# Pairwise field products: couples of fields over the whole batch, and all gathers in one row

## The chip, the cores and the metric

The kernel runs on one core of a Trainium2 chip. Its time is the device time of one execution in microseconds (us). All data are 32-bit floats, the indices 32-bit integers.

## The reference

For each of 512 rows, 40 indices pick one 64-element vector from each of 40 tables. For each of the 780 pairs of fields i < j a 64x64 matrix of its own turns the vector of i, and the result's scalar product with the vector of j is one number. These 780 numbers and 16 dense ones go through three layers.

```
e = stack([tbl_f[ids[:, f]] for f in range(40)], axis=1)      # 512 x 40 x 64
p, q = e[:, rowidx], e[:, colidx]                              # the 780 pairs i < j
z = einsum('bie,fie,bif->bi', p, param, q)                     # 512 x 780
h = concatenate([z, dense_ctx], axis=1)                        # 512 x 796
h = maximum(h @ W_top1 + b_top1, 0)                            # 796 x 512
h = maximum(h @ W_top2 + b_top2, 0)                            # 512 x 256
y = h @ W_top3                                                 # 256 x 1
```

## The kernel before, in words

The batch lies as 4 blocks of 128 rows. Two fields 2k and 2k+1 make a **couple**; there are 20, and the work goes from couple 19, which has the fewest later fields, to couple 0. Two **passes** (PASSES) go over the couples, each with 2 blocks of the batch, so that each couple comes twice.

For a couple, TensorE turns the gathered vectors of both fields (turn_x, L348), ScalarE copies the result to xT (L533), and field 2k then lies in rows 0 to 63 of the TensorE array, field 2k+1 in rows 64 to 127. The couple's matrices come from HBM as w, one load a couple and pass (load, L286), which waits until the couple three before has been used.

A **unit** is up to 1024 columns: one field i, one block (or two) of the batch, and up to 16 later fields j. TensorE multiplies xT by w into one of three PSUM tiles of two banks (fill, L425; one call is 2 weight loads and 2 matmuls in the trace); where two units of a couple's halves follow each other, their calls are interleaved, so that both row halves of the array work. VectorE multiplies the PSUM tile by the vectors of the fields j (L511) into a ring in SBUF. Sums over 64 elements give entries of z, in one of four ways, dealt out by share_units from the table SHARES: VectorE alone (L497, ring prod_v); ScalarE, one accumulating copy per sum (L556, ring prod_s); GpSimd adds the halves (L333, ring prod_h) and VectorE sums the rest; or TensorE adds eighths by 16 matmuls with the identity (sum_unit, L404) and VectorE sums the rest. The table's lines are (from unit, ScalarE's, TensorE's, GpSimd's share); VectorE has what is left.

The gathers are indirect DMAs on GpSimd's queue, one for a field and a block, 128 rows of 256 bytes each (gather, L317). The 80 of the first pass come first; the 80 of the second are placed between GpSimd's halvings from unit 44 on (GATHER_FROM). GpSimd runs its program in order, and its first halving is unit 50 or later, so the first few gathers of the second pass follow the 80 at once. A couple's turn waits for its own gathers.

One PSUM bank (abank) serves everything else in a fixed order (place, bank_at): turns, the transposes of z in groups of 128 columns (turn_group, L357), and the layers (fill_abank, L378). TensorE fills it, ScalarE empties it. Layers of the first pass run inside the second; those of the second run at the end, with its first-layer parts ("part") added in by VectorE (L519).

Of the kernel before, what the change touches and what calls it, by code (L numbers as in the profile page):

```python
# [12 lines left out]


PASSES = 2
# [17 lines left out]
TURN_BACK = 6  # L33

GATHER_FROM, GATHER_STEP = 44, 1.6


SHARES = [(0, 0.22, 0.2, 0.0), (50, 0.2, 0.16, 0.35), (176, 0.16, 0.16, 0.6)]


def cut_units(N, E, BB):

    units, couples = [], []
    per = BB // PASSES
    for s in range(PASSES):
        at_z = 0  # L50
        for k in range(N // 2 - 1, -1, -1):
            couples.append({"s": s, "k": k, "first": len(units)})
            chunks = []
            for half in (0, 1):
                i = 2 * k + half
                j, mine = i + 1, []
                while j < N:
                    n = min(2 * BANK // E, N - j)
                    mine.append((half, i, j, n))
                    j += n  # L60
                chunks.append(mine)
            for t in range(max(len(c) for c in chunks)):
                now = [c[t] for c in chunks if t < len(c)]
                at = {}
                for half, i, j, n in now:
                    at[half] = at_z
                    at_z += n
                for c in range(s * per, (s + 1) * per):
                    for half, i, j, n in now:
                        two = per > 1 and n * E <= BANK  # L70
                        if two and (c - s * per) % 2:
                            continue
                        units.append({"s": s, "q": len(couples) - 1, "half": half, "i": i, "j": j, "n": n, "c": c,
                                      "blocks": 2 if two else 1, "w": (j - 2 * k - 1 - half) * E, "z": at[half],
                                      "cols": n * E * (2 if two else 1)})
            couples[-1]["end"] = len(units)
    return units, couples


def pair_order(N, E, BB):  # L80

    units, _ = cut_units(N, E, BB)
    order = {}
    for d in units:
        if d["s"] == 0:
            for q in range(d["n"]):
                order[d["z"] + q] = (d["i"], d["j"] + q)
    return [order[at] for at in range(len(order))]


def share_units(units, E):
# [19 lines left out]
def pairwise_tower_kernel(nc, dense_ctx, ids, tables, param, W_top1, b_top1, W_top2, b_top2, W_top3, out):  # L111
# [3 lines left out]
    PER = BB // PASSES  # L115
    COUPLES = N // 2
# [7 lines left out]
    assert 2 * E == P and B % (P * PASSES) == 0 and N % 2 == 0  # L124

    units, couples = cut_units(N, E, BB)
    NU, NQ = len(units), len(couples)
    share_units(units, E)
# [10 lines left out]
    def group_end(s, g):  # L139
        return max(u for u in range(NU) if units[u]["s"] == s and units[u]["z"] + DC < (g + 1) * P)  # L140

    def width(q):
        return (N - 1 - 2 * couples[q]["k"]) * E
# [13 lines left out]
    for q in range(1, NQ):  # L157
        back = 0 if q < COUPLES // 2 else TURN_BACK
        place(max(couples[q]["first"] - back, couples[q - 1]["first"] + (1 if back else 0)), ("x", q, 0))
    LATE = []  # L160
    for s in range(PASSES):
        at = 0
        for g in range(G):
            at = max(at, group_end(s, g) + 8)
            if s + 1 == PASSES and at >= NU - 8:
                LATE.append(g)
            else:
# [457 lines left out]
```

## Time and profile before

| | |
|---|---|
| time of three runs | 588.84, 597.94, 601.91 us; median 597.94 |
| profiled execution | 594.01 us, of it 592.2 us span |
| VectorE busy | 345.5 us (58%) |
| TensorE matmuls busy | 419.0 us (71%) |
| GpSimd busy | 237.3 us (40%) |
| ScalarE busy | 174.7 us (29%) |
| indirect DMAs | 160, 2.4 us each from issue to landing |

The span is the time from the first to the last instruction of the program. A wait is put down to the engine or DMA whose semaphore event came last by the trace; "remote" or "an unknown queue" means that the trace shows no event close enough that could have ended it, and "issue" that the engine waited for nothing that the trace shows. TensorE's clock is granted by a throttle and given as a share of 2.4 GHz.

### The profile page before, as it was taken

To read this page: it belongs to the slowest core of one execution; us is meant where nothing else is said; L and a number is where in the kernel's file an instruction comes from. 1 tells how busy PE (TensorE), PEld (TensorE's weight loads), DVE (VectorE), ACT (ScalarE), POOL (GpSimd) and SP (SyncE) were. 2 spreads that over 40 slices of the span, in tenths; PEclk is the share of its full clock that TensorE was granted. 3 is DMA by queue.
4 is the path that set the end of the run, shared out by engine and by line. 5 is a ranking of instruction groups with operands and counts; after the bars stand their busy time and mean duration, and the time that the engine had idled before them with its cause. 6 is when DMAs were issued, how large, how long until landed. Compare 5 with 4: busy or idle time off the path is not lost.

```text
span 592.2 us, 5930 instructions
## 1 busy us (share of the span) xinstructions
PE 419.0 (71%) x1756; PEld 234.4 (40%) x1756; DVE 345.5 (58%) x420; ACT 174.7 (29%) x1271; POOL 237.3 (40%) x240
## 2 busy tenths in 40 slices
PE   0440002067979988989887798677888998868878
PEld 0230001043645545544443465355434544434454
DVE  0201000067799986797859346335778989866920
ACT  1102000024353542344315313313343443242211
POOL 6777777200000365355535343233446344432400
PEclk9999999578899997797959689888899999988986
DMA  6312111022122222230001312112222222200000
GB/s 191 86 27 55 27 26 26 13 72 89 53 89 92 76 85 88 93 99 11 15 16 36 86 41 89 51 59 65 70 74 81 75 78 83 86 2 0 0 1 0
DMA packets 13755, 34.11 MB, mean 58 GB/s; under 512 B 4991, under 2 KB 6271, under 8 KB 12700
## 3 DMA queue, kind: packets, MB, share of 16 engines
q1 hardware_dynamic: 8604, 28.49, 14.5%
q0 software_dynamic: 5120, 5.25, 3.9%
q8 instruction: 14, 0.23, 0.2%
q14 instruction: 17, 0.14, 0.1%
HBM read 33.73 MB, written 0.00 MB: 57 GB/s over the span
## 4 chain that ended last, share of the span: by engine, by line
PE 46%; DVE 19%; another core or an unknown queue 14%; issue 10%; ACT 9%; DMA 1%; POOL 1%; DVEq 0%; ACTq 0%
PE upsum L434 26%; PE vbank L413 10%; ACT prod_s L556 8%; DVE prod_h L511 6%; DVE z L497 6%; PE abank L374 4%; DVE prod_s L511 4%; DVE prod_v L511 3%; PE upsum L374 1%; PE abank L353 1%; DMA emb<-tbl,rows_id 1%; PE upsum L472 1%; ACT xT L533 1%; PE abank L368 1%
## 5 line engine op out<-in xcount | busy, mean ns | idle before, releaser
L434 PE MATMUL upsum<-w,xT 64*128 64x512 f32 (+6 forms) x920 | 267.3, 607 | 120.1 <-issue 65.7
L556 ACT ACTIVATE prod_s<-prod_s 128x64 f32<-128x64 f32 x599 | 143.7, 241 | 229.3 <-DVE prod_s L511 206.5
L434 PEld LDWEIGHTS upsum<-w,xT 64*128 64x128 f32 x920 | 110.3, 205 | 239.2 <-issue 139.5
L333 POOL TENSOR_TENSOR prod_h<-prod_h 128x512 f32<-128x512 f32 (+8 forms) x74 | 84.9, 1148 | 278.0 <-DVE prod_h L511 277.8
L319 POOL DMA_INDIRECT emb<-tbl,rows_id x160 | 151.7, 948 | 43.6 <-issue 37.8
L511 DVE TENSOR_TENSOR prod_h<-upsum,emb 128x1024 f32<-128x1024 f32 (+9 forms) x110 | 120.0, 1097 | 66.7 <-PE upsum L434 60.1
L511 DVE TENSOR_TENSOR prod_v<-upsum,emb 128x1024 f32<-128x1024 f32 (+10 forms) x76 | 74.8, 990 | 127.2 <-remote 79.7
L556 ACT ACTIVATION_READ_ACCUMULATOR prod_s<-prod_s 128x1 f32 x599 | 112.0, 187 | 1.6 <-issue 1.6
L413 PEld LDWEIGHTS vbank<-prod_h,ident 128*128 128x128 f32 x576 | 80.9, 225 | 29.5 <-issue 16.9
L413 PE MATMUL vbank<-prod_h,ident 128*128 128x128 f32 (+6 forms) x576 | 87.9, 316 | 3.5 <-DVE prod_h L511 3.2
L497 DVE TENSOR_REDUCE z<-prod_v 128x16 f32<-128x1024 f32 (+10 forms) x76 | 74.5, 981 | 0.0
L511 DVE TENSOR_TENSOR prod_s<-upsum,emb 128x1024 f32<-128x1024 f32 (+8 forms) x44 | 46.5, 1058 | 26.4 <-PE upsum L434 21.9
L533 ACT ACTIVATE xT<-abank 128x256 f32<-128x256 f32 x40 | 14.8, 371 | 118.1 <-remote 66.8
L497 DVE TENSOR_REDUCE z<-prod_h 128x16 f32<-128x512 f32 (+8 forms) x74 | 45.7, 617 | 0.0
L353 PE MATMUL abank<-ident,emb 128*128 128x128 f32 x80 | 19.5, 331 | 24.5 <-DMA emb<-tbl,rows_id 15.9
L374 PE MATMUL abank<-zT,w 128*128 128x256 f32 (+1 forms) x96 | 26.6, 429 | 10.4 <-ACT xT L533 8.4
L374 PEld LDWEIGHTS abank<-zT,w 128*128 128x128 f32 (+1 forms) x96 | 19.5, 213 | 17.8 <-issue 15.0
L353 PEld LDWEIGHTS abank<-ident,emb 128*128 128x128 f32 x80 | 9.4, 160 | 41.9 <-issue 37.2
L368 PE MATMUL abank<-ident,z 128*128 128x128 f32 (+1 forms) x28 | 6.4, 317 | 12.2 <-ACT xT L533 10.9
L519 DVE TENSOR_TENSOR h<-upsum,h 128x256 f32<-128x256 f32 x4 | 1.7, 423 | 15.5 <-PE upsum L374 15.5
L497 DVE TENSOR_REDUCE z<-vbank 128x16 f32<-128x128 f32 (+6 forms) x36 | 9.6, 266 | 1.9 <-PE vbank L413 1.9
L368 PEld LDWEIGHTS abank<-ident,z 128*128 128x128 f32 (+1 forms) x28 | 3.0, 144 | 17.5 <-issue 17.5
(25 smaller groups left out, 49.6 us busy)
## 6 DMA issues: line engine op xcount, KB each, us to landing
emb<-tbl,rows_id POOLq DMA_INDIRECT x160, 2.4
w<-param SPq DMA_DIRECT2D x2, 1248.0 KB
w<-param SPq DMA_DIRECT2D x2, 1184.0 KB
w<-param SPq DMA_DIRECT2D x2, 1120.0 KB
w<-param SPq DMA_DIRECT2D x2, 1056.0 KB
w<-param SPq DMA_DIRECT2D x2, 992.0 KB
w<-param SPq DMA_DIRECT2D x2, 928.0 KB
w<-param SPq DMA_DIRECT2D x2, 864.0 KB
```

The lines of the kernel that those rows point to most:

```text
L319: pool.indirect_dma_start(emb[:, c, f, :], None, tables[f], bass.IndirectOffsetOnAxis(ap=rows_id[:, c, f:f + 1].bitcast(U32), axis=0),).th ...
L333: pool.tensor_tensor(p[:, :, 0, :], p[:, :, 0, :], p[:, :, 1, :], ALU.add).then_inc(halved, 1)
L353: last = pe.transpose(abank[:, c * P:(c + 1) * P], emb[:, s * PER + c, 2 * k:2 * k + 2, :].rearrange("p i e -> p (i e)"), ident[:])
L368: last = pe.transpose(abank[0:rows_of(g), c * P:(c + 1) * P], z[:, s * PER + c, g * P:g * P + rows_of(g)], ident[:])
L374: last = pe.matmul(to, w1[0:rows_of(g), g, m * P:(m + 1) * P], zT[0:rows_of(g), s, g, :], start=(g == groups[0]), stop=(g == groups[-1]))
L413: last = pe.matmul(to, ident[:], v[:, k, :, :], start=(k == 0), stop=(k == SUMS - 1))
L434: last = pe.matmul(upsum[u % U_TILES][:, bank, 0:hi - lo], xT[rows, d["q"] % X_SLOTS, (c % PER) * P:(c % PER + 1) * P], w[rows, d["q"] % W ...
L472: last = pe.matmul(upsum[2][:, n, 0:PB], w2[:, m, n * P:(n + 1) * P], h1[:, s, m, :], start=(m == 0), stop=(m == M1 - 1))
L497: dve.tensor_reduce(z_view(u), v, AX_X, ALU.add).then_inc(reduced, 1)
L511: dve.tensor_tensor(to, u_view(u), f, ALU.mult).then_inc(multiplied, 1)
L533: act.activation(xT[:, q % X_SLOTS, :], abank[:, 0:PB], ACT.Copy).then_inc(abank_free, 1)
L556: last = act.activation(ring[:, at:at + E], ring[:, at:at + E], ACT.Copy, accum_out=z[:, d["c"] + r, DC + d["z"] + q:DC + d["z"] + q + 1])
```

## The change

Each couple comes once, for all 4 blocks of the batch; only couple 0 (LAST_COUPLES) comes twice, with 2 blocks each time, so there are 21 stretches in place of 40. A unit now holds both fields of the couple: bank 0 has field 2k, bank 1 field 2k+1, and both are multiplied by the same fields j, up to 8 of them, which VectorE reads by a broadcast. A unit takes 4, 2 or 1 blocks of the batch, as many as fit a bank. The pair (2k, 2k+1) itself is a small unit of one row half. param is laid out to match. The gathers run in the order of the couples, 8 for each, all before any other work of GpSimd (GATHER_FIRST is 20, the number of couples, so gather_at stays empty). SHARES changes: the first 20 units are VectorE's alone, and GpSimd has halvings from unit 120 on. The first-layer parts of both batch halves are computed before couple 0 and added back by a matmul with the identity; VectorE's addition at the end is gone. The loop over units on TensorE has no pairs of units any more.

```diff
-TURN_BACK = 6
-
-GATHER_FROM, GATHER_STEP = 44, 1.6
-
-
-SHARES = [(0, 0.22, 0.2, 0.0), (50, 0.2, 0.16, 0.35), (176, 0.16, 0.16, 0.6)]
+TURN_FROM, TURN_BACK = 8, 8
+
+GATHER_FIRST, GATHER_BACK = 20, 20
+
+LAST_COUPLES = 1
+
+
+SHARES = [(0, 0.0, 0.0, 0.0), (20, 0.36, 0.14, 0.0), (120, 0.36, 0.14, 0.5)]
...
+    units, stretches = [], []
+    most = BANK // E
+    parts = [(range(N // 2 - 1, LAST_COUPLES - 1, -1), [(0, BB)]),
+             (range(LAST_COUPLES - 1, -1, -1), [(c, BB // 2) for c in range(0, BB, BB // 2)])]
+    at_z = 0
+    chunks = {}
+    for couples, sets in parts:
+        for k in couples:
+            chunks[k] = [{"k": k, "j": 2 * k + 1, "n": 1, "halves": 1, "w": 0, "z": at_z}]
+            at_z += 1
+            for j in range(2 * k + 2, N, most):
+                n = min(most, N - j)
+                chunks[k].append({"k": k, "j": j, "n": n, "halves": 2, "w": (j - 2 * k - 1) * E, "z": at_z})
+                at_z += 2 * n
+        for first, count in sets:
+            for k in couples:
+                stretches.append({"k": k, "c": first, "count": count, "first": len(units)})
+                for chunk in chunks[k]:
+                    blocks = [b for b in (4, 2, 1) if b <= count and b * chunk["n"] <= most][0]
+                    for c in range(first, first + count, blocks):
+                        units.append(dict(chunk, q=len(stretches) - 1, c=c, blocks=blocks,
+                                          cols=chunk["halves"] * blocks * chunk["n"] * E))
+                stretches[-1]["end"] = len(units)
+    return units, stretches
...
+        if d["halves"] == 1:
+            may = ["scalar"] if "scalar" in may else ["vector"]
...
+    LAST = min(u for u in range(NU) if units[u]["k"] < LAST_COUPLES)
+    EARLY = sum(1 for g in range(G) if group_end(0, g) < LAST)
+    LATE = list(range(EARLY, G))
...
+        at = stretches[q]["first"]
+        if q >= TURN_FROM:
+            at = max(at - TURN_BACK, stretches[max(0, q - X_SLOTS + 1)]["first"] + 1)
+        place(at, ("x", q, 0))
+    at = [0, 0]
+    for g in range(EARLY):
+        for s in range(HALVES):
+            at[s] = place(max(at[s], group_end(s, g) + 8), ("group", s, g))
+    after = max(at)
+    for s in range(HALVES):
+        for m in range(0, M1, 2):
+            after = place(after, ("part", s, m))
+    assert after < group_end(0, G - 1)
+    after = 0
+    for g in LATE:
+        after = place(max(after, group_end(0, g) + H_LAG + 2), ("group", 0, g))
+    for m in range(0, M1, 2):
+        after = place(after, ("layer1", 0, m))
+    after = place(after, ("layer2", 0, 0))
+    place(after, ("layer3", 0, 0))
...
-    gathers = [(q, f, c) for q in range(NQ) for f in (2 * couples[q]["k"] + 1, 2 * couples[q]["k"])
-               for c in range(couples[q]["s"] * PER, (couples[q]["s"] + 1) * PER)]
-    early = N * PER
+    couples = [q for q in range(NQ) if stretches[q]["k"] not in [x["k"] for x in stretches[:q]]]
     gather_at = {}
-    for n in range(early, len(gathers)):
-        gather_at.setdefault(min(int(GATHER_FROM + (n - early) * GATHER_STEP), NU - 1), []).append(n)
+    for q in couples[GATHER_FIRST:]:
+        gather_at.setdefault(max(stretches[q]["first"] - TURN_BACK - GATHER_BACK, 0), []).append(stretches[q]["k"])
...
-            def gather(n):
-                q, f, c = gathers[n]
-                pool.indirect_dma_start(
-                    emb[:, c, f, :], None, tables[f],
-                    bass.IndirectOffsetOnAxis(ap=rows_id[:, c, f:f + 1].bitcast(U32), axis=0),
-                ).then_inc(gathered[q], 16)
-
-            for n in range(early):
-                gather(n)
+            def gather(k):
+                for f in (2 * k + 1, 2 * k):
+                    for c in range(BB):
+                        pool.indirect_dma_start(
+                            emb[:, c, f, :], None, tables[f],
+                            bass.IndirectOffsetOnAxis(ap=rows_id[:, c, f:f + 1].bitcast(U32), axis=0),
+                        ).then_inc(gathered[k], 16)
+
+            for q in couples[:GATHER_FIRST]:
+                gather(stretches[q]["k"])
...
+                d = stretches[q]
+                pe.wait_ge(gathered[d["k"]], 16 * 2 * BB)
                 take_abank()
-                for c in range(PER):
+                for c in range(d["count"]):
...
+            def layer1_late(to, s, m):
+
+                pe.matmul(to, ident[:], h1[:, s, m, :], start=True, stop=False)
+                for g in LATE:
                     last = pe.matmul(to, w1[0:rows_of(g), g, m * P:(m + 1) * P], zT[0:rows_of(g), s, g, :],
-                                     start=(g == groups[0]), stop=(g == groups[-1]))
+                                     start=False, stop=(g == LATE[-1]))
...
+            for u in range(NU):
                 d = units[u]
-                if u == couples[d["q"]]["first"]:
-                    pe.wait_ge(abank_free, bank_count[("x", d["q"], 0)])
-                    pe.wait_ge(w_in[d["q"] % W_SLOTS], 16 * (d["q"] // W_SLOTS + 1))
+                for what, s, m in bank_at.get(u, []):
+                    fill_abank(what, s, m)
+                q = d["q"]
+                if u == stretches[q]["first"]:
+                    pe.wait_ge(abank_free, bank_count[("x", q, 0)])
+                    pe.wait_ge(w_in[q % W_SLOTS], 16 * (q // W_SLOTS + 1))
                 if u >= U_TILES:
 
                     pe.wait_ge(multiplied, u - U_TILES + 1)
-
-            def fill(u, bank):
-                d = units[u]
-                rows = slice(d["half"] * E, (d["half"] + 1) * E)
-                if d["blocks"] == 2:
-                    c, lo, hi = d["c"] + bank, 0, d["n"] * E
-                else:
-                    c, lo, hi = d["c"], bank * BANK, min((bank + 1) * BANK, d["cols"])
-                last = None
-                if hi > lo:
-                    last = pe.matmul(upsum[u % U_TILES][:, bank, 0:hi - lo],
-                                     xT[rows, d["q"] % X_SLOTS, (c % PER) * P:(c % PER + 1) * P],
-                                     w[rows, d["q"] % W_SLOTS, d["w"] + lo:d["w"] + hi], start=True, stop=True)
-                if bank == (1 if d["cols"] > BANK or d["blocks"] == 2 else 0):
-                    last.then_inc(u_ready, 1)
-
-            turn_x(0)
-            u = 0
-            while u < NU:
-
-                both = (u + 1 < NU and units[u + 1]["q"] == units[u]["q"] and units[u + 1]["half"] != units[u]["half"])
-                now = [u, u + 1] if both else [u]
-                for v in now:
-                    for what, s, m in bank_at.get(v, []):
-                        fill_abank(what, s, m)
-                for bank in (0, 1):
-                    for v in now:
-                        if bank == 0:
-                            begin(v)
-                        fill(v, bank)
-                for v in now:
-                    if v in sum_at:
-                        sum_unit(sum_at[v])
-                u += len(now)
+                n = d["n"] * E
+                for c in range(d["blocks"]):
+                    at = (d["c"] + c - stretches[q]["c"]) * P
+
+                    for h in range(d["halves"]):
+                        rows = slice(h * E, (h + 1) * E)
+                        last = pe.matmul(upsum[u % U_TILES][:, h, c * n:(c + 1) * n], xT[rows, q % X_SLOTS, at:at + P],
+                                         w[rows, q % W_SLOTS, d["w"]:d["w"] + n], start=True, stop=True)
+                last.then_inc(u_ready, 1)
+                if u in sum_at:
+                    sum_unit(sum_at[u])
...
+                if d["blocks"] == 1 or d["halves"] == 1:
+
+                    f = emb[:, d["c"]:d["c"] + d["blocks"], d["j"]:d["j"] + d["n"], :].rearrange("p c j f -> p c (j f)")
+                    f = f.broadcast_to([P, d["halves"] * d["blocks"], d["n"] * E])
+                    to = ring.rearrange("p (h q) -> p h q", q=d["n"] * E)
+                    by = upsum[u % U_TILES][:, 0:d["halves"], 0:d["blocks"] * d["n"] * E]
+                    if d["halves"] == 1:
+                        by = by[:, 0, :].rearrange("p (c q) -> p c q", c=d["blocks"])
                 else:
-                    to, f = ring, f[:, 0, :]
-                dve.tensor_tensor(to, u_view(u), f, ALU.mult).then_inc(multiplied, 1)
+                    f = emb[:, d["c"]:d["c"] + d["blocks"], d["j"]:d["j"] + d["n"], :].rearrange("p c (h j) f -> p h c (j f)", h=1)
+                    f = f.broadcast_to([P, 2, d["blocks"], d["n"] * E])
+                    to = by_field(u, ring)
+                    by = upsum[u % U_TILES][:, :, 0:d["blocks"] * d["n"] * E].rearrange("p h (c q) -> p h c q", c=d["blocks"])
+                dve.tensor_tensor(to, by, f, ALU.mult).then_inc(multiplied, 1)
...
-            for m in range(M1):
-                dve.wait_ge(l1_done, m + 1)
-                dve.tensor_tensor(h1[:, s, m, :], upsum[m // 2][:, m % 2, 0:PB], h1[:, s, m, :], ALU.add).then_inc(h1_sum, 1)
...
-                act.wait_ge(h1_sum, m + 1)
-                act.activation(h1[:, s, m, :], h1[:, s, m, :], ACT.Relu).then_inc(h1_ready, 1)
+                act.wait_ge(l1_done, m + 1)
+                act.activation(h1[:, s, m, :], upsum[m // 2][:, m % 2, 0:PB], ACT.Relu).then_inc(h1_ready, 1)
...
-                part[half, :, j - i - 1, :] = by_e[:, pair(i, j), :]
+                part[half, :, j - 2 * k - 1, :] = by_e[:, pair(i, j), :]
```

## Rows read from the trace of the kernel before

**Rows 1.** The page: busy engines and transfers in 40 slices of 14.8 us.

```profile
PE   0440002067979988989887798677888998868878
DVE  0201000067799986797859346335778989866920
POOL 6777777200000365355535343233446344432400
PEclk9999999578899997797959689888899999988986
```

**Rows 2.** Timeline of GpSimd, the first row of gathers: start us, us, instruction [idle before].

```profile
3.15 1.10 POOL L319 DMA_INDIRECT emb<-tbl,rows_id  x1 [1.69 <-DMA rows_id<-ids]
4.56 0.94 POOL L319 DMA_INDIRECT emb<-tbl,rows_id  x1 [0.30 <-issue]
...
22.05 0.94 POOL L319 DMA_INDIRECT emb<-tbl,rows_id  x1 [0.30 <-issue]
...
108.19 0.94 POOL L319 DMA_INDIRECT emb<-tbl,rows_id  x1 [0.30 <-issue]
```

**Rows 3.** Timeline of TensorE, VectorE and ScalarE beside that row of gathers.

```profile
29.61 3.35 PE L434 MATMUL upsum<-w,xT 64*128 64x448 f32 x8 [4.36 <-issue]
...
32.89 3.67 PE L413 MATMUL vbank<-prod_h,ident 128*128 128x64 f32 x16
...
36.36 0.63 PE L353 MATMUL abank<-ident,emb 128*128 128x128 f32 x2
...
45.98 0.96 DVE L511 TENSOR_TENSOR prod_s<-upsum,emb 128x768 f32<-128x768 f32 x1 [4.43 <-remote]
...
96.44 0.38 ACT L533 ACTIVATE xT<-abank 128x256 f32<-128x256 f32 x1 [41.90 <-remote]
...
96.88 3.87 PE L434 MATMUL upsum<-w,xT 64*128 64x512 f32 x12 [59.88 <-issue]
...
113.25 0.76 DVE L511 TENSOR_TENSOR prod_v<-upsum,emb 128x576 f32<-128x576 f32 x1 [65.32 <-remote]
...
118.79 1.22 DVE L511 TENSOR_TENSOR prod_h<-upsum,emb 128x1024 f32<-128x1024 f32 x1 [4.65 <-remote]
...
121.66 0.76 DVE L511 TENSOR_TENSOR prod_v<-upsum,emb 128x576 f32<-128x576 f32 x1 [0.99 <-remote]
```

**Rows 4.** Timeline of TensorE just behind it: the same kinds of work.

```profile
122.13 2.71 PE L434 MATMUL upsum<-w,xT 64*128 64x512 f32 x8 [21.01 <-ACT xT L533]
124.77 3.22 PE L413 MATMUL vbank<-prod_h,ident 128*128 128x128 f32 x16
```

**Rows 5.** Windows: us, busy time of each engine (instructions), granted clock, DMA share, GB/s.

```profile
60.00:90.00 30.00, 0.00 (x0) 0.00 (x0) 0.00 (x0) 0.00 (x0) 22.68 (x25) 1.00 0.12 26
...
200.00:250.00 50.00, 46.05 (x181) 24.75 (x179) 39.95 (x47) 19.09 (x149) 26.38 (x26) 0.86 0.27 91
```

**Rows 6.** Windows of VectorE's products alone (L511): us, busy (instructions), clock, DMA share, GB/s.

```profile
150.00:300.00 150.00, 86.68 (x82) 0.92 0.21 70
425.00:550.00 125.00, 74.51 (x69) 0.96 0.17 58
122.00:562.60 440.60, 230.15 (x220) 0.90 0.19 62
```

**Rows 7.** Groups of instructions by line and shape: busy us, mean ns | idle before.

```profile
L511 DVE TENSOR_TENSOR prod_v<-upsum,emb 128x1024 f32<-128x1024 f32 x34 | 41.4, 1217 | 13.8 <-PE upsum L434 13.8
L497 DVE TENSOR_REDUCE z<-prod_v 128x16 f32<-128x1024 f32 x34 | 41.1, 1209 | 0.0
L497 DVE TENSOR_REDUCE z<-prod_h 128x16 f32<-128x512 f32 x50 | 33.8, 675 | 0.0
L497 DVE TENSOR_REDUCE z<-vbank 128x16 f32<-128x128 f32 x24 | 6.8, 282 | 1.9 <-PE vbank L413 1.9
L556 ACT ACTIVATE prod_s<-prod_s 128x64 f32<-128x64 f32 x599 | 143.7, 241 | 229.3 <-DVE prod_s L511 206.5 <-issue 20.0 <-DVE prod_v L511 2.9
L333 POOL TENSOR_TENSOR prod_h<-prod_h 128x512 f32<-128x512 f32 x50 | 63.2, 1265 | 219.9 <-DVE prod_h L511 219.8
L511 DVE TENSOR_TENSOR prod_v<-upsum,emb 128x256 f32<-128x256 f32 x1 | 0.4, 413 | 0.0
```

**Rows 8.** Timeline of the end: start us, us, instruction [idle before].

```profile
562.65 0.95 DVE L511 TENSOR_TENSOR prod_v<-upsum,emb 128x768 f32<-128x768 f32 x1
...
572.13 0.41 PE L368 MATMUL abank<-ident,z 128*128 128x128 f32 x2 [0.66 <-ACT h L541]
...
573.95 8.87 PE L374 MATMUL upsum<-zT,w 128*128 128x256 f32 x16 [0.46 <-ACT zT L539]
...
582.74 6.33 PE L472 MATMUL upsum<-h,w 128*128 128x256 f32 x16
```

More of the change, by code:

```diff
@@ L30 @@
 SUMS = 8
-TURN_BACK = 6
-GATHER_FROM, GATHER_STEP = 44, 1.6
-SHARES = [(0, 0.22, 0.2, 0.0), (50, 0.2, 0.16, 0.35), (176, 0.16, 0.16, 0.6)]
+TURN_FROM, TURN_BACK = 8, 8
+GATHER_FIRST, GATHER_BACK = 20, 20
+LAST_COUPLES = 1
+SHARES = [(0, 0.0, 0.0, 0.0), (20, 0.36, 0.14, 0.0), (120, 0.36, 0.14, 0.5)]
 def cut_units(N, E, BB):
[L47 to L77, printed above, removed]
@@ L123, in pairwise_tower_kernel @@
     PB = PER * P
[L124 to L128, printed above, removed]
+    assert 2 * E == P and BB == 4 and B == BANK and N % 2 == 0 and M1 % 2 == 0 and M2 == 2
+    units, stretches = cut_units(N, E, BB)
+    NU, NQ = len(units), len(stretches)
+    share_units(units)
     def done_by(engine, u):
@@ L139, in group_end @@
     def group_end(s, g):
-        return max(u for u in range(NU) if units[u]["s"] == s and units[u]["z"] + DC < (g + 1) * P)
+        return max(u for u in range(NU) if units[u]["c"] < (s + 1) * PER and units[u]["c"] + units[u]["blocks"] > s * PER
+                   and units[u]["z"] + DC < (g + 1) * P)
     def width(q):
-        return (N - 1 - 2 * couples[q]["k"]) * E
+        return (N - 1 - 2 * stretches[q]["k"]) * E
+    LAST = min(u for u in range(NU) if units[u]["k"] < LAST_COUPLES)
+    EARLY = sum(1 for g in range(G) if group_end(0, g) < LAST)
+    LATE = list(range(EARLY, G))
     bank_at = {}
@@ L157, in pairwise_tower_kernel @@
     for q in range(1, NQ):
[L158 to L166, printed above, removed]
-            else:
-                at = place(at, ("group", s, g))
-        if s + 1 < PASSES:
-            for m in range(M1):
-                at = place(at + 3, ("layer1", s, m))
-            at += 4
-            for m in range(M2):
-                at = place(at + 4, ("layer2", s, m))
-            place(at + 6, ("layer3", s, 0))
-        else:
-            assert LATE and LATE[0] > 0
-            for m in range(M1):
-                at = place(at, ("part", s, m))
+        at = stretches[q]["first"]
[18 more added lines that the diff above has]
+    place(after, ("layer3", 0, 0))
     bank_order = [("x", 0, 0)] + [e for u in range(NU + 1) for e in bank_at.get(u, [])]
     bank_count = {e: n + 1 for n, e in enumerate(bank_order)}
-    EVENTS = len(bank_order)
     sum_at = {u + T_LAG: u for u in range(NU) if units[u]["by"] == "tensor"}
@@ L235, in pairwise_tower_kernel @@
         dense_in = sem("dense_in")
-        gathered = [sem(f"gathered{q}") for q in range(NQ)]
+        gathered = [sem(f"gathered{k}") for k in range(N // 2)]
         w_in = [sem(f"w_in{t}") for t in range(W_SLOTS)]
@@ L287, in load @@
                 if q >= W_SLOTS:
-                    sp.wait_ge(u_ready, couples[q - W_SLOTS]["end"])
-                k = couples[q]["k"]
-                at = sum(N - 1 - 2 * x for x in range(COUPLES - 1, k, -1)) * E
+                    sp.wait_ge(u_ready, stretches[q - W_SLOTS]["end"])
+                at = sum(N - 1 - 2 * x for x in range(N // 2 - 1, stretches[q]["k"], -1)) * E
                 sp.dma_start(w[:, q % W_SLOTS, 0:width(q)], param[:, at:at + width(q)]).then_inc(w_in[q % W_SLOTS], 16)
@@ L337, in _ @@
             pe.wait_ge(ident_ready, 1)
-            sums = [0]
             events = [0]
```

118 lines of the change are left out of this document (53 added, 65 removed).

## The prediction, on record before the changed kernel was run

> **What bounds the kernel now.** I read the slices of the page first, then the timeline of the first 125 us, the windows, and last the groups by shape. The slices [rows 1] show a hole: from about 45 us to 105 us TensorE and VectorE do next to nothing, while GpSimd is two thirds busy. Behind it both run at seven to nine tenths until the end. So there are two stages with different limits, and the change touches both.
>
> The first stage. GpSimd issues gathers one every 1.25 us from 3.15 us on; the last of the row starts at 108.19 us. That is 85 of them ((108.19 - 4.56) / 1.2485 = 83, and two), the 80 of the first pass and the five that stand ahead of the first halving [rows 2]. The fields of the first couples are there early, the sixteenth gather starts at 22.05 us. Yet TensorE crawls. Follow its own work through what waits for it [rows 3]. Eight weight-load-and-matmul pairs of two units start at 29.61; the first unit needs six, the second two more. Then come 16 pairs of a sum and two of a turn, in program order. VectorE's product of the second unit starts at 45.98, ScalarE's copy of the turn at 96.44: 50.46 us for 18 pairs, 2.80 us each, though the modelled times of these matmuls are 3.67 and 0.63 us. The next three units give 16.37 us for six pairs (96.88 to 113.25) and 5.54 us for two (to 118.79), 2.73 and 2.77 each. The third unit, four pairs more, is there 2.87 us later: the crawl ended between, at about 119.5 us. "Remote" in these rows means that the trace names no releaser; the engine that was late is TensorE. Just behind it eight such pairs take some 2.7 us together and 16 some 3.2 us [rows 4], a tenth.
>
> The clock is not it: 1.00, the 2.4 GHz level, was granted from 60 to 90 us, where nothing ran but gathers, and the transfers were 26 GB/s. Nor is it gathers as such: from 200 to 250 us GpSimd puts them between its halvings and TensorE is busy 46 of 50 us [rows 5]. What the crawl goes with is the unbroken row of gathers, plus a lag of 10.4 us (109.1 to 119.5).
>
> The second stage. VectorE's products alone took 230.15 us of 440.6 us (122 to 562.6): the stage is 1.91 times as long as its products. In its dense stretches, 150 to 300 and 425 to 550 us, it is 275 / 161.2 = 1.71 times [rows 6]; between lie the layers of the first pass and the narrow couples of the second.
>
> **The change, part by part.**
>
> *Gathers in one row.* All 160 stand ahead of GpSimd's first halving: the last starts at 4.56 + 158 x 1.2485 = 201.8 us and is issued by 202.8. If the crawl goes with the row, it ends at 213 us (same lag) or 222 (a lag that grows with the row, 10.4 x 160/85 = 19.6). I take 217.8. TensorE starts couple 1 when 16 gathers have landed, at about 24.6 us, as now, and does (217.8 - 24.6) / 2.8 = 69 pairs. A couple's turn is 4 pairs now (4 blocks), its single unit 8, a chunk unit 4 calls at least. Couple 1 (counted from the first): 4 + 8 + 16 = 28; couple 2: 4 + 8 + 2 x 8 = 28; 13 are left for couple 3, its turn, its single and half a unit. Done by then: 256 + (256 + 1024) + (256 + 2048) + 256 = 4096 columns, 4 of 195 times 1024. No sums of TensorE or ScalarE lie in these units (share 0 before unit 20); a sum would cost 45 us there.
>
> *The rest, 191 x 1024 columns.* Products: 191 x 1.217 = 232.4 us [rows 7], and some 2 us because 18 singles of 256 columns take 0.413 in place of 0.304 each: 234 us. The product with a broadcast operand is not in this trace. As many elements are read and written, so 1.217 is its nearest row and the value I take; were each run of 256 columns to cost as an instruction of its own, it would be 1.65, but few units have such runs. Less than 1.217 is excluded, since the same 1024 elements come from PSUM.
>
> *Sums* (counted from the new shares). VectorE alone 62.0 x 1024 columns (59.8 before), ScalarE 64.3 (37.4), TensorE 24.3 (31.8), GpSimd 44.5 (65.9). VectorE's part after the crawl is 58 x 1.209 + 44.5 x 0.675 + 25 x 0.282 = 107 us, with the products 341 us: it is still the engine with most to do. ScalarE has 64.3 x 16 x 0.241 = 248 us and copies of some 25, beside it; without that cover it is 273 of the stage. GpSimd has 45 x 1.265 = 57 us, hidden. TensorE has 25 sums for 36 and 520 calls for 460: 11 x 16 pairs fewer, 60 x 2 pairs more, 56 pairs at 0.2 to 0.33 us, a gain of 11 to 18 us at most, on an engine beside VectorE; taken as nothing.
>
> *Order on TensorE.* Units no longer come in twos, so one product frees one tile of three; that can only shorten waits. Layers remain on TensorE and the one bank. So the stage lies between 1.71 times its products (the dense stretches, since the narrow couples now fall into the crawl) and 1.91 (as it was). I take 1.75, near the dense one, the rest for the layers: 234 x 1.75 = 409.5 us.
>
> *Loads of w.* 21 in place of 40, each still behind the stretch three back, which is now twice as long. Hidden: transfers are busy 0.19 of the time from 122 us on [rows 6]. Nothing, and nothing gained; if the cover were gone, a few us of each of the last loads.
>
> *The end.* Now 29.5 us lie between the start of the last product and the end of the span [rows 8]. The first-layer parts, which hold the last transposes back until 572.1 us, move ahead; VectorE's last sums (three, some 2.6 us after that product) then bind, a gain of 6 us. The identity adds half to 16 matmuls of 8.87 us, 4.4 us. I take 28.
>
> *Sum.* 217.8 + 409.5 + 28 + 1.8 outside the span (594.01 - 592.2) = 657 us. The profiled execution was 594.01, the median of the runs is 597.94, the runs spread by 2.2%; so about 2% can be told from no change.
>
> **A rule against this reading.** The rows show matmuls at a tenth of their rate for as long as gathers are issued without a break [rows 2, 3]. The Trainium skill (SBUF — State Buffer, "Who interferes with whom") says that DMA has ports of its own and never contends with a compute engine. No row here shows a port. By that rule the crawl has another cause, tied to the start of the program, and the sum would be the second rival's.
>
> **Rivals.**
>
> 1. *The crawl grows with the row*, the forecast: 600 to 702 us. The upper end is 222 + 234 x 1.91 + 29.5 + 1.8. For it: 18 pairs, then six, then two at one pace, all beside gathers, and no crawl beside scattered ones. Against: one stretch of one trace.
>
> 2. *The crawl belongs to the start and ends at 119.5 us again.* Then 34 pairs are done (couple 1 and a turn), 193.5 x 1024 columns are left, products 237 us, and it is 119.5 + 237 x 1.75 + 28 + 1.8 = 564 us, faster. Gathers keep ahead: a couple's eight take 10 us, and by 119.5 us ten couples are in. For it: all other loads fall into the first 50 us too. Against: they are over by 60 us, and the crawl goes on unchanged.
>
> 3. *The crawl grows, but VectorE then runs without a pause*, as decoupled units allow at best: 217.8 + 341 + 28 + 1.8 = 589 us, no change. Against: no stretch so far did; it was at 85% or less.
>
> 4. *ScalarE's order.* It empties the one bank between its 16-sum units of 3.9 us, and has 1.7 times as many; each of the 38 turns, groups and layers behind the crawl can hold TensorE for up to 3.9 us. At half of that it adds 74 us: 731. It decides where ScalarE has a unit waiting whenever a bank is filled. Against: it is busy 273 of 410 us, and 18 turns come 8 units early or fall among VectorE's own units.
>
> **How the numbers follow.** Chances: 0.66, 0.16, 0.10, 0.08. The likeliest gives 657. Slower by over 2% (above 610): nearly all of 1, and 4: 0.72. Within 2%: 3 and the low edge of 1, 0.12. Faster: 2, 0.16. The range 584 to 704 takes in 1, most of 3 and the milder half of 4, about 0.78; 564 and the hard end of 4 are left out.
>
> **What would show it.** In the changed kernel's trace: gathers every 1.25 us until about 203 us; products of VectorE as rare as one in ten us or more until 213 to 222 us, with about seven units done; then a stage of some 410 us in which products fill 1 part in 1.75; 28 us behind the last product. If VectorE is busy from 120 us on, rival 2 holds and the crawl is not the gathers'. If it resumes at 218 us and ends by 590, the pace of the second stage was mis-sized. If TensorE waits for ScalarE's copies in total over 50 us there, it is rival 4.

## The result and the profile after

The changed kernel takes 654.72 us (median of ten runs, 652.27 to 657.58) against 593.68 us (586.7 to 602.78): 1.110 times as long, 95% interval 1.105 to 1.115. Its profiled execution took 657.33 us, of it 655.5 us span. The forecast was 657.

The page of the changed kernel, 40 slices of 16.4 us; beside [rows 1] the hole now reaches into the fourteenth slice, to about 225 us. GpSimd's row of gathers fills it, and the clock is at 0.9 or more throughout:

```profile
PE   0400030002020184597798787778989989997968
DVE  0000000001011295598979597979889981695140
POOL 6777777777772000000000000002334430242010
PEclk9999999999999995888899697887999999998576
```

The timeline of GpSimd: the row keeps its pace of 1.25 us [rows 2] and ends at 202.8 us.

```profile
200.62 0.94 POOL L312 DMA_INDIRECT emb<-tbl,rows_id  x1 [0.30 <-issue]
201.87 0.94 POOL L312 DMA_INDIRECT emb<-tbl,rows_id  x1 [0.30 <-issue]
```

The timeline of VectorE's products in the hole (start us, us, instruction [idle before]; the line of products is now L497, [rows 3] show the hole of before):

```profile
29.39 0.42 DVE L497 TENSOR_TENSOR prod_v<-upsum,emb 128x256 f32<-128x256 f32 x1 [10.61 <-issue]
...
125.36 1.23 DVE L497 TENSOR_TENSOR prod_v<-upsum,emb 128x1024 f32<-128x1024 f32 x1 [20.84 <-remote]
...
147.76 1.23 DVE L497 TENSOR_TENSOR prod_v<-upsum,emb 128x1024 f32<-128x1024 f32 x1 [20.85 <-remote]
...
192.56 0.96 DVE L497 TENSOR_TENSOR prod_v<-upsum,emb 128x768 f32<-128x768 f32 x1 [9.65 <-remote]
...
203.76 0.96 DVE L497 TENSOR_TENSOR prod_v<-upsum,emb 128x768 f32<-128x768 f32 x1 [9.91 <-remote]
...
222.66 0.96 DVE L497 TENSOR_TENSOR prod_v<-upsum,emb 128x768 f32<-128x768 f32 x1 [7.29 <-remote]
...
229.61 0.42 DVE L497 TENSOR_TENSOR prod_v<-upsum,emb 128x256 f32<-128x256 f32 x1 [5.13 <-PE upsum L432]
231.44 1.22 DVE L497 TENSOR_TENSOR prod_v<-upsum,emb 128x1024 f32<-128x1024 f32 x1 [0.55 <-PE upsum L432]
```

A unit of couple 2 has four calls of 256 columns, eight weight-load-and-matmul pairs: 125.36 to 147.76 is 22.40 us, 2.80 a pair. One of couple 3 has four pairs of 384 columns: 192.56 to 203.76 is 11.20 us, again 2.80. So the pace doesn't depend on the size of the call (256 and 384 columns here). Behind the row's end it quickens (four pairs in 9.1 us to 222.66), and from 229.61 on units come at full speed. I put the end of the crawl at 224 us, 21 us behind the row's end. Eleven units, 7 x 1024 columns, are done.

Windows of the changed kernel (columns: PE, PEld, DVE, ACT, POOL busy with instruction counts, then clock, DMA share, GB/s; the second fence is products alone, as [rows 6]):

```profile
24.00:120.00 96.00, 12.54 (x60) 10.19 (x60) 3.86 (x6) 1.19 (x2) 72.53 (x78) 1.00 0.13 29
218.00:626.00 408.00, 331.92 (x1564) 187.93 (x1566) 307.28 (x329) 267.43 (x2098) 54.59 (x44) 0.89 0.10 33
```

```profile
222.66:626.00 403.34, 223.69 (x204) 0.89 0.10 34
240.00:420.00 180.00, 97.61 (x90) 0.85 0.11 37
420.00:600.00 180.00, 116.03 (x104) 0.95 0.09 34
```

Behind the hole the stage is 403.34 / 223.69 = 1.80 times its products. The groups by shape show that the broadcast costs nothing ([rows 7]: 1217 ns before):

```profile
L497 DVE TENSOR_TENSOR prod_h<-upsum,emb 128x1024 f32<-128x1024 f32 x65 | 78.4, 1216 | 36.9 <-PE upsum L432 36.7
```

The timeline of the last units and the end, to compare with [rows 8]. The second of the last two products starts at about 628.6 us, 26.9 us before the span's end; VectorE's last sums now hold back TensorE's last transposes:

```profile
609.48 1.22 DVE L497 TENSOR_TENSOR prod_h<-upsum,emb 128x1024 f32<-128x1024 f32 x1 [9.14 <-PE upsum L432]
617.79 1.23 DVE L497 TENSOR_TENSOR prod_s<-upsum,emb 128x1024 f32<-128x1024 f32 x1 [7.09 <-PE upsum L432]
...
623.93 1.23 DVE L497 TENSOR_TENSOR prod_h<-upsum,emb 128x1024 f32<-128x1024 f32 x1 [4.32 <-PE upsum L432]
...
627.68 1.81 DVE L497 TENSOR_TENSOR prod_v<-upsum,emb 128x768 f32<-128x768 f32 x2
...
632.50 0.58 PE L360 MATMUL abank<-ident,z 128*28 128x128 f32 x2 [4.22 <-DVE z L475]
```

### The profile page after: what moved, and what is told of

Its sections match the earlier page's. It is cut to its first block, busy times and chain, and to the rows that moved or that the text cites. A ratio compares the mean times of both kernels' runs of the same rounds, so it can differ in the third digit from the quotient of the medians.

```text
span 655.5 us, 6486 instructions
## 1 busy us (share of the span) xinstructions
PE 378.5 (58%) x1716; PEld 218.1 (33%) x1716; DVE 328.3 (50%) x355; ACT 274.7 (42%) x2112; POOL 208.2 (32%) x211
## 4 chain that ended last, share of the span: by engine, by line
PE 33%; another core or an unknown queue 22%; issue 20%; DVE 17%; ACT 7%; DVEq 0%; ACTq 0%
PE upsum L432 17%; PE vbank L411 6%; ACT prod_s L536 6%; DVE prod_v L497 5%; DVE z L475 5%; DVE prod_s L497 4%; DVE prod_h L497 3%; PE abank L386 3%; PE abank L368 1%; PE upsum L368 1%; PE upsum L451 1%; PE abank L394 1%; PE upsum L366 1%; PE abank L366 1%
## 5 line engine op out<-in xcount | busy, mean ns | idle before, releaser
L432 PE MATMUL upsum<-w,xT 64*128 64x512 f32 (+4 forms) x1040 | 247.9, 584 | 221.5 <-issue 145.9
L536 ACT ACTIVATE prod_s<-prod_s 128x64 f32<-128x64 f32 x1028 | 246.1, 241 | 95.5 <-DVE prod_s L497 95.5
L536 ACT ACTIVATION_READ_ACCUMULATOR prod_s<-prod_s 128x1 f32 x1028 | 192.3, 187 | 0.0
L497 DVE TENSOR_TENSOR prod_v<-upsum,emb 128x1024 f32<-128x1024 f32 (+2 forms) x69 | 75.9, 1109 | 225.2 <-remote 107.8
L326 POOL TENSOR_TENSOR prod_h<-prod_h 128x512 f32<-128x512 f32 (+1 forms) x45 | 56.4, 1255 | 369.3 <-DVE prod_h L497 369.2
L497 DVE TENSOR_TENSOR prod_h<-upsum,emb 128x1024 f32<-128x1024 f32 (+1 forms) x70 | 83.1, 1196 | 36.9 <-PE upsum L432 36.7
L497 DVE TENSOR_TENSOR prod_s<-upsum,emb 128x1024 f32<-128x1024 f32 (+2 forms) x77 | 79.8, 1039 | 42.0 <-PE upsum L432 42.0
L475 DVE TENSOR_REDUCE z<-prod_v 128x16 f32<-128x1024 f32 (+2 forms) x69 | 75.9, 1101 | 0.0
L411 PE MATMUL vbank<-prod_h,ident 128*128 128x128 f32 (+1 forms) x400 | 56.4, 299 | 3.9 <-DVE prod_h L497 3.9
L475 DVE TENSOR_REDUCE z<-prod_h 128x16 f32<-128x512 f32 (+1 forms) x45 | 30.0, 669 | 0.0
```

The lines of the kernel that those rows point to most:

```text
L326: pool.tensor_tensor(p[:, :, 0, :], p[:, :, 0, :], p[:, :, 1, :], ALU.add).then_inc(halved, 1)
L411: last = pe.matmul(to, ident[:], v[:, k, :, :], start=(k == 0), stop=(k == SUMS - 1))
L432: last = pe.matmul(upsum[u % U_TILES][:, h, c * n:(c + 1) * n], xT[rows, q % X_SLOTS, at:at + P], w[rows, q % W_SLOTS, d["w"]:d["w"] + n], ...
L475: dve.tensor_reduce(z_view(u), v, AX_X, ALU.add).then_inc(reduced, 1)
L497: dve.tensor_tensor(to, by, f, ALU.mult).then_inc(multiplied, 1)
L536: last = act.activation(ring[:, at:at + E], ring[:, at:at + E], ACT.Copy, accum_out=z[:, d["c"] + c, to:to + 1])
```

## The experiments

The theory, as it stood before the experiments: an indirect gather is worked off by something that the compute engines need too, in some 1.4 us each; GpSimd issues one every 1.25 us, so a queue builds up, and until it is empty TensorE hands on one instruction, weight load or matmul, per gather worked off (2 x 1.4 = 2.8 us a pair). To test it, a pause is put behind each gather:

```
+  def pause():
+      pool.memset(rest[:], 0.0).then_inc(rested, 1)   # rest is 128 x W
+      rests[0] += 1
+      pool.wait_ge(rested, rests[0])
   ... indirect_dma_start(...).then_inc(gathered[k], 16)
+  pause()
```

**1. The changed kernel with W = 512.**

> The changed kernel with a fill of a spare 128x512 tile, waited for, behind each of the 160 gathers, so that the row is broken: the same gathers, but one every 1.7 to 2.1 us in place of 1.25. Theory (an unbroken row at 1.25 us is more than something on the way can serve, one gather per 1.40 us, and the rest queues up): no crawl at all, weight-load-and-matmul pairs beside the gathers in 0.2 to 0.4 us, although the gathers now last until about 300 us; a couple's eight take some 15 us, which binds for the first eight or nine couples, and the end comes at 480 to 530 us. Rival A (every gather costs the other engines some 1.3 us wherever it stands): the crawl is as long or longer, 655 us or more. Rival B (the crawl lies in the new units, their many short matmuls): it lasts as before, to about 224 us, and 640 to 670 us.

508.08 us, 0.854 times the kernel before (0.844 to 0.863). GpSimd's timeline shows the new pace, 1.76 us; the window from 24 to 120 us, in the second fence, shows VectorE busy 45.4 us where it was 3.9:

```profile
42.24 0.95 POOL L321 DMA_INDIRECT emb<-tbl,rows_id  x1 [0.27 <-POOL rest L314]
...
44.00 0.95 POOL L321 DMA_INDIRECT emb<-tbl,rows_id  x1 [0.27 <-POOL rest L314]
```

```profile
24.00:120.00 96.00, 49.62 (x220) 39.45 (x220) 45.43 (x50) 11.30 (x70) 81.03 (x110) 0.86 0.18 42
```

The gathers end 84 us later (the last is issued at 285.9 us), and the kernel is 147 us faster. So the hole comes neither from how much is gathered nor from when it arrives, but from the spacing of the gathers.

**2. The kernel before with the same pause.**

> The kernel before with the same fill behind each gather. Theory: the crawl of its first 120 us goes; its 80 first gathers take some 155 us, four a couple, so a couple is in every 8 us and work is bound by gathers for the first eight or so couples; 500 to 545 us. Rival A: 594 us or more, with a crawl to 120 us or beyond.

542.2 us, 0.908 times (0.899 to 0.916). The hole of [rows 1] was a crawl of the same kind. The window from 24 to 120 us in the kernel before, and then with the pause (in an execution of 548.28 us), shows VectorE busy 6.6 us and 62.9 us:

```profile
24.00:120.00 96.00, 12.31 (x42) 7.64 (x42) 6.56 (x9) 4.18 (x26) 64.40 (x69) 0.91 0.13 32
24.00:120.00 96.00, 74.11 (x328) 42.47 (x330) 62.91 (x73) 31.59 (x237) 81.04 (x110) 0.86 0.31 85
```

On the same chip 508.08 / 542.2 = 0.937: with the same pause in both, which takes the crawl out of both, the changed kernel is the faster one by 6%. The unbroken row of gathers turns that into a loss.

**3 and 4. Plain loads in place of gathers**, on GpSimd's queue and on SyncE's:

```
-  pool.indirect_dma_start(emb[:, c, f, :], None, tables[f], IndirectOffsetOnAxis(...))
+  pool.dma_start(emb[:, c, f, :], tables[f][c * P:(c + 1) * P, :])      # 4: sp.dma_start
```

> The changed kernel with each indirect gather replaced by a plain load of 128 fixed rows of the same table, issued on the same GpSimd queue without a break (the indices are left out, so other rows are read). If the crawl comes from descriptors that GpSimd's software makes, whatever they point to: a crawl as before, 640 to 670 us. If from the indirection alone (an index for each row): no crawl, 470 to 510 us.

> The same plain loads issued from the sync engine's queue, between the loads of the matrices; GpSimd has halvings alone (the indices are left out). Theory (the crawl comes with what GpSimd's queue issues): no crawl, 460 to 510 us. Rival C (160 loads of 128 rows of 256 bytes crowd the DMA engines, whoever issues them): a crawl of 100 us or more, over 560 us.

461.7 and 463.43 us (one run each), and no crawl; the first is even below its forecast of 470 to 510 us. GpSimd's timeline of the first, then the same window of the first and of the second:

```profile
19.71 50.46 POOL L312 DMA_DIRECT2D emb<-tbl  x96
```

```profile
24.00:120.00 96.00, 68.90 (x336) 40.94 (x336) 75.19 (x80) 38.06 (x282) 63.52 (x121) 0.86 0.29 85
```

```profile
24.00:120.00 96.00, 66.17 (x311) 40.59 (x312) 72.39 (x77) 38.18 (x282) 0.00 (x0) 0.80 0.30 81
```

Ninety-six loads of as many bytes, 50.46 / 96 = 0.53 us apart from the same queue, leave VectorE busy 75.2 us of 96. So it is neither GpSimd's queue nor the rate of transfers (85 GB/s against the 29 of the crawl): it takes indirect gathers.

**5. Two rows of 80**, the second where units already run at full speed:

```
-  for q in couples[:GATHER_FIRST]:
+  for q in couples[:10]:
+      gather(stretches[q]["k"])
+  pool.wait_ge(multiplied, 32)
+  for q in couples[10:]:
       gather(stretches[q]["k"])
```

> The changed kernel with GpSimd waiting between its first 80 gathers and the other 80 until 32 units have been multiplied: two unbroken rows, the second in the middle of the work. Theory (any unbroken row makes the crawl, once some 16 to 20 gathers have run ahead): a first crawl to about 113 us, full speed until the second row starts (170 to 200 us), and a second crawl from some 20 us into that row until 10 us behind it, pairs of 2.8 us in it; in all 630 to 680 us. Rival D (the crawl needs the start of the program, with cold buffers or its loads): the first crawl alone, 540 to 580 us.

645.69 us (one run). The timeline of GpSimd and VectorE about the second row:

```profile
179.01 0.94 POOL L312 DMA_INDIRECT emb<-tbl,rows_id  x1 [76.16 <-DVE prod_h L500]
...
186.88 0.96 DVE L500 TENSOR_TENSOR prod_s<-upsum,emb 128x768 f32<-128x768 f32 x1
...
229.59 1.22 DVE L500 TENSOR_TENSOR prod_h<-upsum,emb 128x1024 f32<-128x1024 f32 x1 [9.90 <-remote]
...
240.86 1.23 DVE L500 TENSOR_TENSOR prod_v<-upsum,emb 128x1024 f32<-128x1024 f32 x1 [8.92 <-remote]
...
291.38 1.22 DVE L500 TENSOR_TENSOR prod_v<-upsum,emb 128x1024 f32<-128x1024 f32 x1 [36.96 <-remote]
```

Eight microseconds into the second row the products stop, sooner than the 20 us that were expected; then they come 11.2 us per four pairs, 2.80 a pair, until about 291 us, 13 us behind the row's last gather (277.63 us). So the crawl needs no start of a program. Nor is it TensorE's alone. ScalarE has sums to do in the second crawl, and its timeline shows the instructions themselves mostly 1.40 us apart, some 0.70 or 2.10, with no wait that the trace shows. Behind the crawl they start 0.09 to 0.15 us apart:

```profile
202.96 0.26 ACT L539 ACTIVATE prod_s<-prod_s 128x64 f32<-128x64 f32 x1 [1.19 <-issue]
204.36 0.20 ACT L539 ACTIVATION_READ_ACCUMULATOR prod_s<-prod_s 128x1 f32 x1 [1.14 <-issue]
...
291.16 0.20 ACT L539 ACTIVATION_READ_ACCUMULATOR prod_s<-prod_s 128x1 f32 x1 [0.44 <-issue]
291.26 0.24 ACT L539 ACTIVATE prod_s<-prod_s 128x64 f32<-128x64 f32 x1
```

The window from 200 to 280 us shows a granted clock of 0.52, near the lower level of 1.2 GHz, where the crawl of the changed kernel had 1.00; the pace is the same 2.80 us a pair.

```profile
200.00:280.00 80.00, 10.23 (x30) 5.46 (x30) 7.15 (x6) 13.49 (x58) 59.45 (x63) 0.52 0.13 26
```

From each row's first gather to the end of its crawl: at most 1.40 us a gather for the first row ((115.07 - 3.14) / 80), 1.40 for the second ((291.2 - 179.01) / 80, by ScalarE), 1.38 in the changed kernel ((224 - 3.22) / 160). That is the 1.4 us that the theory needs.

**6 and 7. Shorter pauses**, W = 8 (a gather every 1.34 us) and W = 128 (every 1.44).

> As the first paced kernel, with a fill of 8 columns in place of 512: a gather every 1.30 to 1.35 us, under the 1.40 us of one step in the crawl. If a gather takes 1.40 us to be served and the rest queues up: the queue grows by only 0.05 to 0.10 us a gather, so the crawl starts later (20 gathers x 0.15 us of lead are used up after 30 to 60 gathers, at 40 to 80 us) and then is the same, pairs of 2.8 us until some 10 us behind the last gather at 215 us: 590 to 650 us. If it is the break as such, the wait of GpSimd for its own fill, that lets the others through: no crawl, 470 to 500 us.

> The same with a fill of 128 columns: a gather every 1.42 to 1.46 us, just over 1.40 us. Both readings of the first paced kernel say no crawl; gathers end at about 235 us in place of 285, a couple's eight take 11.6 us in place of 14, and with some eight couples bound by them the end comes 15 to 25 us earlier than there: 480 to 497 us. If 1.40 us is not the limit, some crawl is left: over 510 us.

630.23 and 507.49 us (one run each). At 1.34 us, under the service time, the crawl stays, but the pairs are uneven. The timeline of VectorE with W = 8:

```profile
106.66 0.96 DVE L507 TENSOR_TENSOR prod_v<-upsum,emb 128x768 f32<-128x768 f32 x1 [3.41 <-remote]
111.57 0.96 DVE L507 TENSOR_TENSOR prod_v<-upsum,emb 128x768 f32<-128x768 f32 x1 [3.63 <-remote]
115.10 0.96 DVE L507 TENSOR_TENSOR prod_v<-upsum,emb 128x768 f32<-128x768 f32 x1 [1.71 <-remote]
119.33 0.96 DVE L507 TENSOR_TENSOR prod_v<-upsum,emb 128x768 f32<-128x768 f32 x1 [2.42 <-remote]
```

Four pairs take 3.5 to 4.9 us here, not 11.2, and the crawl is there before 40 us (16 pairs took 8.0 us, to 37.81). So the time came out as the theory has it, its steady pace of 2.8 us not. One reason is that the crawl holds GpSimd too, which waits for its own fills. GpSimd's timeline has a fill of 0.12 us at 108.69, and the gather behind it 1.50 us after the fill's end:

```profile
110.31 0.95 POOL L321 DMA_INDIRECT emb<-tbl,rows_id  x1 [1.50 <-POOL rest L314]
```

With such waits the 160 gathers of this run lie (224.35 - 3.24) / 159 = 1.39 us apart on average, not 1.34. At 1.44 us nearly all of the crawl is gone; six short waits of the kind remain (143 to 182 us, the longest 6.06 us). The 480 to 497 us forecast for W = 128 were missed: gathers that end 50 us earlier than with W = 512 gave nothing.

**8. Sixteen gathers without a pause, then W = 128**, halvings from unit 96:

```
+  rests[0] += 1
+  if rests[0] > 16:
+      pool.memset(rest[:], 0.0).then_inc(rested, 1)
+      pool.wait_ge(rested, rests[0] - 16)
```

> The same with the first 16 gathers without a fill, the other 144 with 128 columns, and GpSimd's halvings from unit 96 on in place of 120. Theory: the first 16 run before any crawl showed in the trace (the sixteenth ended at 23 us), so couple 1 is there 3 us earlier and nothing else changes; halvings earlier take sums off VectorE for some 24 units, 5 to 12 us; 465 to 492 us. If a queue of 16 gathers is not worked off at 1.44 us a gather, a slow crawl stays through the first 100 us or more: over 520 us.

531.1 us (0.898 times the kernel before, 0.880 to 0.917), 24 us more than the one run of experiment 7, whose first 16 are spaced too. The forecast of 465 to 492 us was missed; what had been set against it, over 520 us, came. The window of this run, and then that of experiment 7:

```profile
24.00:120.00 96.00, 40.72 (x177) 30.64 (x179) 39.44 (x44) 8.80 (x46) 77.78 (x135) 0.77 0.20 45
```

```profile
24.00:120.00 96.00, 55.63 (x246) 41.27 (x248) 50.98 (x56) 18.34 (x120) 77.78 (x135) 0.82 0.22 52
```

Both issue 135 instructions on GpSimd there; behind sixteen that were not spaced VectorE is 11.5 us behind. The halvings of both lie behind this window, so they don't make this difference. That something built up by sixteen gathers goes away slowly at 1.44 us fits the theory; its pairs of 2.8 us are not there. The earlier halvings of this run were not tried by themselves.

**9 to 11. Fewer gathers in the row.** The first couples' gathers with W = 128, the others one by one among the units (in 10 with halvings from unit 20 on):

```
-  GATHER_FIRST, GATHER_BACK = 20, 20
+  GATHER_FIRST, GATHER_FROM, GATHER_STEP = 8, 12, 1.1       # 11: 9, 28, 0.9
   ...
   for what in gather_at.get(u, []):
+      pool.wait_ge(multiplied, u)
       gather(*what)
```

> The changed kernel with 64 gathers in the first row, 1.44 us apart (a memset of 128 columns behind each), and the other 96 one by one beside the units from unit 12 on, 1.1 units apart, each behind the product of the unit before. Shares of sums as in the changed kernel. Theory (gathers that are spaced by 1.44 us or more cost the compute engines next to nothing): the first eight couples are in at about 97 us, 30 x 1024 columns are done by then, the other 165 at some 2.05 to 2.2 us each and 27 us behind: 462 to 500 us, under the 508 of the row spaced by 1.77. If single gathers among busy engines cost as much as in the row: over 520 us.

> As the one before, with GpSimd's halvings from unit 20 on (a share of 0.3, from unit 120 on 0.45), since GpSimd is no longer taken by a row of gathers. Theory: VectorE's own sums fall by about a quarter between units 20 and 120 and the stretch where VectorE binds gets shorter: 450 to 490 us, up to 15 us under the one before. Rival: TensorE's matmuls bind there (they are 0.8 busy without a crawl), then within 5 us of the one before.

> The kernel with scattered gathers again, with 72 in the spaced row in place of 64 and the other 88 from unit 28 on, 0.9 units apart, in place of from unit 12 on. In the one before, GpSimd came out of the spaced row behind the units whose gathers it held, and issued 15 of them 1.25 us apart, from 95.75 to 113.28 us; beside them TensorE did single matmuls 1.4 or 2.8 us apart (100 to 126 us: busy 8.6 of 26). Theory: even 15 in a row make a crawl; without that stretch some 15 us come back, 485 to 500 us. Rival: the couples are late there in any case (TensorE waits 41.8 us for gathers' landing in all), then 503 to 512 as before, and TensorE's idle time there is put down to the gathers' landing.

507.53, 511.87 and 507.86 us; to the kernel before 0.864 (0.856 to 0.873), 0.867 (0.859 to 0.875) and 0.858 (0.850 to 0.866). None beats experiment 1, and all three forecasts were missed (462 to 500, 450 to 490 and 485 to 500 us). Experiment 10 lies within 5 us of 9, as its rival had it, so the earlier halvings gave nothing. In 9, fifteen gathers went out 1.25 us apart between 95.75 and 113.28 us, since the units they waited for had long passed. The timeline of TensorE there shows single matmuls, and then the window from 100 to 126 us:

```profile
106.28 0.37 PE L444 MATMUL upsum<-w,xT 64*128 64x256 f32 x1 [0.66 <-issue]
107.69 0.47 PE L444 MATMUL upsum<-w,xT 64*128 64x256 f32 x1 [1.03 <-issue]
110.50 0.58 PE L444 MATMUL upsum<-w,xT 64*128 64x256 f32 x1 [2.34 <-issue]
```

```profile
100.00:126.00 26.00, 8.64 (x45) 5.10 (x41) 9.60 (x9) 9.43 (x65) 12.76 (x14) 0.69 0.18 43
```

They start 1.41 and 2.81 us apart, once and twice the 1.40 us. In 11 the same window, without that stretch:

```profile
100.00:126.00 26.00, 15.79 (x89) 10.69 (x88) 13.36 (x14) 9.99 (x74) 11.29 (x17) 0.80 0.16 40
```

So a row of 15, behind 64 spaced ones, is enough for a small crawl; but the 15 us expected back didn't come. By 320 us VectorE had done 5 us more than in 9 (216.6 against 211.5 us busy from 24 us on), and the rest of the run took it back (110.4 against 117.0 us busy in 320 to 480). The rival that put the rest down to late gathers isn't shown either; why all spaced versions end near 508 us, and the plain loads at 462, is only partly settled: TensorE waits 61.4 us for gathers to land in experiment 1, 41.8 in 9, and 12.9 with plain loads.

## Why the prediction was right

**The gathers.** The row ends at 202.8 us, as foreseen. The crawl goes with it and its lag grew with the row (21 us for 160 gathers, 10.4 for 85), the upper of the two bounds: 224 us, where the middle, 217.8, was taken. That term was 6 us short.

**The work done in the crawl.** Seven units, 4 x 1024 columns, were foreseen by its end; eleven, 7 x 1024, came. 69 pairs were counted from 24.6 us on. From the product at 29.39 to that at 222.66 lie 72 pairs (16 of couple 1, 28 each of couples 2 and 3), 2.68 us each, since the first few and the last ones were quicker: the pace held. But the turn and the first unit of couple 1, 12 pairs, were done by 29.39, at full speed, where the forecast let them crawl. That made most of the 3 x 1024 columns. Why there was no crawl yet, 26 us into this row, isn't shown: in experiment 5 it is there 8 us into the second row.

**The second stage.** 1.80 in place of 1.75, inside its bounds, on 223.7 us of products in place of 234: from 224 to the last product 404.6 us, where 409.5 were forecast. Of the ten microseconds of products that are missing, 3.7 are the 3 x 1024 columns done before, and 3 lie behind 626 us. The rest is the forecast's own: 234 adds up the times of single products, while its 1.71 to 1.91 are worked out from the busy time of windows, where what two products overlap counts once. So the products were put too high and the ratio too low, and that the two nearly cancel is luck. The stage isn't even: 180 / 97.61 = 1.84 from 240 to 420 us, at a clock of 0.85, and 180 / 116.03 = 1.55 from 420 to 600. About 20 us went near its end, where the late layers on TensorE made VectorE wait 9.14, 7.09 and 4.32 us in turn.

**The end.** 26.9 us for 28. The sum is 224 + 404.6 + 26.9 + 1.8 = 657.3 for 657; errors of 6.2, -4.9 and -1.1 us cancelled. The mechanism was right; that the sum is right to the microsecond is luck.

**The rivals.** The crawl isn't the start's (2): experiment 5 brings it back at 187 us. VectorE without a pause (3) would have needed a stage at 341 us. ScalarE's order (4) isn't there: TensorE waits 49.0 us for ScalarE's copies of turns in all, about the 50 that were to show it, but 31.27 of them are one wait that ends at 227.54 us, with the crawl, and behind it the stage is as short as forecast.

**Slips in the working.** The upper end of the first rival adds up to 222 + 446.9 + 29.5 + 1.8 = 700 us, not 702, and its low end of 600 isn't worked out; its own lower bounds give 213 + 234 x 1.71 + 28 + 1.8 = 643. Against the third rival stands that VectorE was busy 85% or less in every stretch so far, but [rows 1] has three slices in a row with a nine, 90% or more. The range 584 to 704 takes in that rival's 589 us, so the time inside it doesn't tell the two apart; the crawl until 224 us and the stage of 404.6 us behind it do.

**The rule.** With plain loads at 85 GB/s no engine crawled; there the Trainium skill (SBUF — State Buffer, "Who interferes with whom") and the runs agree. For indirect gathers 1.25 us apart the measurement decides against what follows from it: 654.72 us with them, 508.08 with the same transfers spaced. No run shows a port. Since the crawl outlasts the gathers' last packet by some 20 us (the last section), these runs don't show that transfers are what the engines contend with; what gathers and engines share stays open.

## What to carry to other kernels

An unbroken row of indirect gathers costs the compute engines far more than its transfers: look in the slices for a stretch in which a gather queue is busy and everything else all but stops. Space gathers out (here 1.44 us or more apart from the very first one, which one run shows; four show 1.76) or put them between other work; a useless memset behind each was worth 147 us. And two versions should be compared with such a stretch taken out of both, since here it hid that the changed kernel is 6% the faster when both rows are spaced alike.

## What the hardware showed that was not expected

Beside an unbroken row of indirect gathers 1.25 us apart a pair of weight load and matmul takes 2.80 us, whatever its size (64 to 512 columns here), at a granted clock of 1.00 and at one of 0.52, and ScalarE mostly starts one instruction in 1.40 us. The crawl lasts about 1.4 us for each gather of the row and outlives the last issue by 10 to 21 us. It isn't all or nothing: at a spacing of 1.34 us pairs took about 1 us in places. The same queue's plain loads, 0.53 us apart, show none of it.

If something builds up beside such a row, it is not the transfers. The DMA view of the changed kernel from 24 to 205 us has the packets of the gathers' queue, q0, and one packet of instructions (the first two lines). The view from 204.5 to 226 us, while the crawl goes on, has no packet of q0 any more, only those of a load of w and one more of instructions (the last two; the columns are packets, MB, share of 16 engines):

```profile
q0 software_dynamic: 4617, 4.73, 11.7%
...
q14 instruction: 1, 0.01, 0.0%
...
q1 hardware_dynamic: 144, 0.43, 6.7%
q8 instruction: 1, 0.02, 0.3%
```

So the gathers' transfers are over some 20 us before the crawl ends, and with one packet in 181 us the loading of code is no likely cause. The theory of the experiments fits the spacings at which the crawl comes and goes, then, but it isn't shown as a mechanism: what takes about 1.40 us a gather, and holds up the engines for it, is open. No run shows either whether recording the trace adds to it.

On ScalarE the instructions themselves are late (experiment 5). Whether TensorE's are, or only the news of their end, the traces don't settle: in experiment 9 single matmuls stand 1.41 us apart, but in the changed kernel TensorE's own records can lie far ahead of what waits for them (the timeline of TensorE, 24 matmuls of units whose products come at 102.97, 125.36 and 147.76 us):

```profile
81.14 5.49 PE L432 MATMUL upsum<-w,xT 64*128 64x64 f32 x24 [45.57 <-issue]
```
